# Four staging slots and an unsplit third key tile in a two-layer transformer kernel

### What is the reference?

```python
x = x + _layernorm(_L0_attn_ref(_layernorm(x), ...))     # window attention and latent attention
x = x + _layernorm(_L0_ffn_ref(_layernorm(x), ...))      # ternary weights
x = x + _layernorm(_L1_attn_ref(_layernorm(x), ...))
x = x + _layernorm(_L1_ffn_ref(_layernorm(x), ...))
...
def _L1_attn_ref(x, wqkv, wo, q_norm_w, k_norm_w):       # N_HEADS = 16, HEAD_DIM = 64
    q, k, v = to_heads(split(x @ wqkv.T))
    q, k = _rope(_rmsnorm(q, q_norm_w)), _rope(_rmsnorm(k, k_norm_w))
    attn = softmax(where(causal, q @ k.T * D ** -0.5, -inf))
    return (attn @ v) @ wo.T
def _L1_ffn_ref(hidden_states, gate_w, gate_up_w, down_w):
    gu = einsum('th,efh->etf', x, gate_up_w)             # E = 8, F = 512
    hact = up * gelu(gate)
    expert_out = einsum('etf,ehf->eth', hact, down_w)
    return einsum('eth,te->th', expert_out, combine)     # combine: weights of the best two
```

### What was edited?

Two more slots are taken from `stage` for the chunks behind the attention's; the chunks go round four slots, and each load waits for the split of the chunk that had the slot before it (or, for a new slot, for what used the memory). The third key tile (`WHOLE = 2`) keeps its exponentials and its values in fp32: one exponential instead of two, no subtraction, one fp32 product instead of three of bf16. The values are copied in three pieces and their low parts are made in two. Two of the buffers of the transposed output move from `stage` to `first_w`.

```diff
-OFF1 = (0, 1024, 2048, 1408)
+OFF1 = (0, 1024, 0, 1408)
-PIECES1 = ((0, 1024), (1024, 2048), (2048, 2560))
+PIECES1 = ((0, 1024), (1024, 2048))
+WHOLE = 2
+SPLIT_TILES = ((0, WHOLE), (WHOLE + 1, T))
...
+        v1w = vmem[:, :].rearrange("p (t h d) -> p t h d", t=T, h=H)[:, WHOLE]
...
-        aoT += [region2[:, 6656:7168], stage[:, 1, 0:512], stage[:, 1, 512:1024]]
+        aoT += [region2[:, 6656:7168], first_w[:, 1024:1536], first_w[:, 1536:2048]]
...
-        p1 = [a.bitcast(BF16).rearrange("p (k s) -> p k s", k=2) for a in (region2[:, 4096:6656], region[:, 8192:10752])]
+        p1f = (region2[:, 4096:6656], region[:, 8192:10752])
+        p1 = [a[:, 0:2048].bitcast(BF16).rearrange("p (k s) -> p k s", k=2) for a in p1f]
+        p1w = [a[:, 2048:2560] for a in p1f]
...
-        slots = (stage[:, 2, :], first_w[:, 0:1024])
-        slot_loaded = [sem("slot%d_loaded" % k) for k in range(2)]
+        slots = (stage[:, 2, :], first_w[:, 0:1024], stage[:, 1, :], stage[:, 0, :])
+        slot_loaded = [sem("slot%d_loaded" % k) for k in range(4)]
...
+        def slot_of(k):
+
+            return k % 2 if k < QKV_CHUNKS else (1, 0, 2, 3)[(k - QKV_CHUNKS) % 4]
+
+        def slot_user(k):
+
+            return [j for j in range(k) if slot_of(j) == slot_of(k)]
...
             for k in range(CHUNKS):
                 if k == 1:
                     sp.wait_ge(q0_ps, 2 * NG)
-                if k > 1:
-                    sp.wait_ge(split, k - 1)
-                sp.dma_start(slots[k % 2], staged_chunk(k)[1]).then_inc(slot_loaded[k % 2], 16)
+                if slot_user(k):
+                    sp.wait_ge(split, slot_user(k)[-1] + 1)
+                elif slot_of(k) == 2:
+                    sp.wait_ge(csq_set, 1)
+                elif slot_of(k) == 3:
+                    sp.wait_ge(b_z, 2 * PAIRS)
+                sp.dma_start(slots[slot_of(k)], staged_chunk(k)[1]).then_inc(slot_loaded[slot_of(k)], 16)
...
-                pool.wait_ge(slot_loaded[k % 2], 16 * (k // 2 + 1))
+                pool.wait_ge(slot_loaded[slot_of(k)], 16 * (len(slot_user(k)) + 1))
                 pool.wait_ge(high_loaded[kind], 16)
                 if k == QKV_CHUNKS + DOWN_CHUNKS:
                     pool.wait_ge(b_tr, 2 * PAIRS)
-                pool.tensor_tensor(lo, slots[k % 2], hi, ALU.subtract).then_inc(split, 1)
+                pool.tensor_tensor(lo, slots[slot_of(k)], hi, ALU.subtract).then_inc(split, 1)
...
             def high_values(p):
                 act.wait_ge(pj, 3 * p + 3)
-                act.copy(v1[:, :, 2 * p:2 * p + 2, 0, 0:HD1],
-                         bank(tile_bank(p, 2)).rearrange("p (t h d) -> p t h d", t=T, h=2))\
-                    .then_inc(v1_hi, 1)
+                src = bank(tile_bank(p, 2)).rearrange("p (t h d) -> p t h d", t=T, h=2)
+                act.copy(v1w[:, 2 * p:2 * p + 2, 0:HD1], src[:, WHOLE])
+                for t0, t1 in SPLIT_TILES:
+                    last = act.copy(v1[:, t0:t1, 2 * p:2 * p + 2, 0, 0:HD1], src[:, t0:t1])
+                last.then_inc(v1_hi, 1)
...
-                i, (a, b) = 3 * p + part, PIECES1[part]
+                i = 3 * p + part
+                if part == 2:
+                    act.wait_ge(sc1, i + 1)
+                    act.activation(p1w[p % 2].rearrange("p (h s) -> p h s", h=2), ps[:, slot1(i):slot1(i) + 2, 0:256],
+                                   ACT.Exp, scale=SCALE1).then_inc(e1, 1)
+                    return
+                a, b = PIECES1[part]
...
+            def unit_read(i):
+
+                q, part = divmod(i, 3)
+                if part == 2:
+                    pe.wait_ge(e1, 5 * q + 5)
+                else:
+                    pe.wait_ge(lo1, 2 * q + part + 1)
...
                 if i >= 2:
-                    pe.wait_ge(lo1, i - 1)
+                    unit_read(i - 2)
...
                     for j in range(qb + 1):
                         a = OFF1[j] + hh * (NEXT1[j]) + (qb - j) * P
+                        if j == WHOLE:
+                            last = mm(o, p1w[p % 2][:, a:a + P], v1w[:, h, :], start=False, stop=j == qb)
+                            continue
                         mm(o, part[:, 0, a:a + P], v1[:, j, h, 0, :], start=j == 0, stop=False)
...
             def low_values(p):
                 dve.wait_ge(v1_hi, p + 1)
-                dve.tensor_tensor(v1[:, :, 2 * p:2 * p + 2, 1, 0:HD1], heads_of(bank(tile_bank(p, 2))),
-                                  v1[:, :, 2 * p:2 * p + 2, 0, 0:HD1], ALU.subtract).then_inc(v1_lo, 1)
+                for t0, t1 in SPLIT_TILES:
+                    last = dve.tensor_tensor(v1[:, t0:t1, 2 * p:2 * p + 2, 1, 0:HD1],
+                                             heads_of(bank(tile_bank(p, 2)))[:, t0:t1],
+                                             v1[:, t0:t1, 2 * p:2 * p + 2, 0, 0:HD1], ALU.subtract)
+                last.then_inc(v1_lo, 1)
...
-                for p in now:
-                    low_weights(p, 2)
                 for p in last:
                     attention_rows(p, 1)
```

More of the change, by code:

```diff
@@ L421, in _ @@
             pool.wait_ge(mix_ready, len(GATE_PARTS))
-            pool.memset(v1[:, :, :, 0, HD1:HD1 + 1], 1.0)
-            pool.memset(v1[:, :, :, 1, HD1:HD1 + 1], 0.0).then_inc(v1_ones, 1)
+            for t0, t1 in SPLIT_TILES:
+                pool.memset(v1[:, t0:t1, :, 0, HD1:HD1 + 1], 1.0)
+                pool.memset(v1[:, t0:t1, :, 1, HD1:HD1 + 1], 0.0)
+            pool.memset(v1w[:, :, HD1:HD1 + 1], 1.0).then_inc(v1_ones, 1)
             pool.wait_ge(csq_set, 1)
@@ L1106, in values1 @@
                 if hh:
-                    pe.wait_ge(lo1, 3 * p + 3)
+                    pe.wait_ge(lo1, 2 * p + 2)
+                    pe.wait_ge(e1, 5 * p + 5)
                     pe.wait_ge(v1_lo, p + 1)
@@ L1527, in low_weights @@
                 i, (a, b) = 3 * p + part, PIECES1[part]
-                dve.wait_ge(e1, 2 * i + 2)
+                dve.wait_ge(e1, 5 * p + 2 * part + 2)
                 q = p1[p % 2][:, :, a:b].rearrange("p k (h s) -> p k h s", h=2)
```

### Where does the old version spend its time?

The page is one execution under the profiler, slowest core; times in us unless marked ns, Lnnn a source line. Parts: engine busy times, 40 slices in busy tenths (PEclk is TensorE's granted clock), DMA queues, the critical chain, the costliest instruction groups (busy, mean ns, idle before and its releaser), DMA issues.

```text
span 298.8 us, 7474 instructions; the slowest of 8 cores (291.9 to 298.8 us)
## 1 busy us (share of the span) xinstructions
PE 254.0 (85%) x3021; PEld 185.3 (62%) x3021; DVE 199.3 (67%) x471; ACT 172.4 (58%) x323; POOL 170.2 (57%) x154
## 2 busy tenths in 40 slices
PE   8699988998786758888789789998879899999970
PEld 3345656574343446556667657786358799999960
DVE  3666386448578766899999998653346855555545
ACT  1266955453240665898988986571026566666640
POOL 1515739940000499988797796757413465665551
PEclk9799999999999995899999999999978999999997
DMA  6992430499300000000000005556000000000001
GB/s 150 251 193 71 151 109 0 72 157 136 64 0 0 3 1 0 2 2 2 3 2 2 3 0 151 172 178 179 34 0 1 2 2 1 2 2 3 0 2 35
DMA packets 7474, 15.99 MB, mean 54 GB/s; under 512 B 2032, under 2 KB 4240, under 8 KB 7184
## 3 DMA queue, kind: packets, MB, share of 16 engines
q1 hardware_dynamic: 6576, 11.21, 13.0%
q0 software_dynamic: 432, 3.93, 8.3%
q10 hardware_dynamic: 432, 0.37, 0.5%
HBM read 19.18 MB, written 0.26 MB: 65 GB/s over the span
## 4 chain that ended last, share of the span: by engine, by line
PE 45%; DVE 20%; POOL 14%; issue 10%; ACT 7%; DMA 3%; POOLq 1%; DVEq 0%; ACTq 0%
PE ps L728 40%; POOL gu_b L351 5%; DVE mxw L1522 4%; POOL down_b L351 3%; DVE region L1530 2%; DVE bst L1253 2%; ACT ps L658 1%; DMA stage<-in_gu 1%; DMA x<-in_x 1%; POOL region L478 1%; POOL gu_b L453 1%; PE ps L1034 1%; POOL gu_b L458 1%; DVE ve L1506 1%; DVE x L1287 1%
## 5 line engine op out<-in xcount | busy, mean ns | idle before, releaser
L728 PE MATMUL ps<-region 128*128 128x256 bf16 (+7 forms) x428 | 53.0, 289 | 5.3 <-DVE mxw L1522 3.5
L478 POOL TENSOR_TENSOR region<-stage,region 128x512 bf16<-128x512 f32 x32 | 37.0, 1159 | 34.9 <-ACT region L713 34.7
L728 PE MATMUL ps<-xh,gu_b 128*128 128x256 bf16 x384 | 48.9, 281 | 0.0
L1624 DVE TENSOR_TENSOR stage<-region,ps 128x256 f32<-128x256 f32 x64 | 26.5, 420 | 26.5 <-ACT region L719 26.4
L728 PE MATMUL ps<-masks_b,ident_b 128*128 128x512 bf16 (+2 forms) x167 | 41.0, 353 | 3.4 <-DVE mv L1256 2.7
L728 PEld LDWEIGHTS ps<-xh,gu_b 128*128 128x128 bf16 x384 | 37.6, 101 | 4.7
L728 PEld LDWEIGHTS ps<-region 64*128 64x128 bf16 (+3 forms) x428 | 25.7, 98 | 18.6 <-DVE mxw L1522 5.0
L719 ACT ACTIVATE region<-ps 128x256 f32<-128x256 f32 x64 | 24.3, 384 | 19.8 <-PE ps L728 19.5
L728 PEld LDWEIGHTS ps<-masks_b,ident_b 128*128 128x128 bf16 x167 | 15.4, 99 | 21.6 <-issue 4.4
L1331 DVE TENSOR_REDUCE mxb<-ps 128x2 bf16<-128x512 f32 (+1 forms) x28 | 18.2, 687 | 15.3 <-PE ps L728 15.0
L728 PE MATMUL ps<-down_b,region 128*128 128x128 bf16 x384 | 26.5, 219 | 1.9 <-POOL region L478 1.9
(11 more groups left out here) (207 smaller groups left out, 491.5 us busy)
## 6 DMA issues: line engine op xcount, KB each, us to landing
gu_b<-in_gu POOLq DMA_DIRECT2D x1, 2048.0 KB, 17.6
first_w<-in_gu SPq DMA_DIRECT2D x4, 512.0 KB, 3.9
stage<-in_gu SPq DMA_DIRECT2D x4, 512.0 KB, 4.0
stage<-in_wqkv SPq DMA_DIRECT2D x2, 512.0 KB, 8.1
first_w<-in_down SPq DMA_DIRECT2D x2, 512.0 KB, 4.0
stage<-in_down SPq DMA_DIRECT2D x2, 512.0 KB, 4.1
down_b<-in_down POOLq DMA_DIRECT2D x1, 1024.0 KB, 15.4
wqkv_b<-in_wqkv POOLq DMA_DIRECT2D x1, 768.0 KB, 12.8
```

The source lines that it names most:

```text
L478: pool.tensor_tensor(h1[:, n % 4, 1, :], h1f[:, n % 4, :], h1[:, n % 4, 0, :], ALU.subtract)\
L728: return pe.matmul(o, l, r, start=start, stop=stop, skip_group_check=True)
L1624: dve.tensor_tensor(h1f[:, n % 4, 256 * half:256 * half + 256], gact[:, k % RING, :], ps[:, k % RING, 256:512], ALU.mult).then_inc(h1_read ...
```

### How long did it take before?

| | before |
|---|---|
| time, median of 3 runs | 301.11 us (300.97 to 301.98) |
| time of the profiled execution | 300.56 us |
| its span on the slowest core (core 3) | 298.8 us |
| spans of the eight cores | 291.9 to 298.8 us |
| PE / PEld busy | 254.0 us (85%) / 185.3 us (62%) |
| DVE / ACT / POOL busy | 199.3 us (67%) / 172.4 us (58%) / 170.2 us (57%) |
| DMA | 15.99 MB, mean 54 GB/s |

### Did it help?

Change in run time: -0.81%.

| | before | after |
|---|---|---|
| time, median | 301.04 us (300.94 to 301.98, 4 runs) | 298.32 us (298.19 to 298.82, 4 runs) |
| ratio | | 0.9919, 95% interval 0.9896 to 0.9942 |
| span of the profiled execution, slowest core | 298.8 us (core 3) | 296.6 us (core 1) |
| spans of the eight cores | 291.9 to 298.8 us | 293.6 to 296.6 us |
| PE / DVE / ACT busy | 254.0 / 199.3 / 172.4 us | 255.4 / 193.6 / 169.3 us |

The kernel became faster, by 2.7 us (2.4 us by the ratio), a third of the 8 us that were forecast. VectorE and ScalarE lost busy time as expected. TensorE's busy time rose by 1.4 us, although the stretch at half clock behind the loop is gone.

A forecast was written before the change was run, and what follows sets the result against it. The prediction took full VectorE to bound the attention loop, and the expert weights' low parts, split as transfers arrive, to bound behind it. 3.35 + 2.4 + 2.5 - 0.3, about 8 us, gave 293.0 us, range 289.0 to 297.0 us.

The forecast's parts named there:

- 3.35 us of TensorE idling: Behind the attention loop: TensorE's idling, exactly what the layer norm's inverse root came late, would go with four slots; 3.35 us.
- 2.4 us of half clock: Stretch behind the loop: with no idle time ahead the clock holds, so five busy microseconds at 0.51 shrink by about 2.4 us.
- 2.5 us of VectorE's work: Attention loop: one 0.683 us subtraction fewer per pair, some five pairs, up to 3.4 us; taken as 2.5 us.
- 0.3 us charged for fp32 products: TensorE: two fp32 products replace six bf16 per head, 0.29 against 0.21 us, at most 1.3 us; charged 0.3 us.
- The wait behind the loop: Expert-weight splits run back to back and end before the root is asked for, removing 3.35 us idling and 2.4 us half clock.
- Where that price falls: TensorE in the attention loop: the fp32 products' extra time, at most 1.3 us, would be mostly hidden until the loop's end.

### Why the forecast came out too large

The forecast was 293.0 us from four terms: 3.35 us of TensorE idling removed, 2.4 us of half clock removed, 2.5 us of VectorE's work removed in a full loop, and 0.3 us charged for fp32 products. Measured were 298.32 us, from 301.04 us.

The main cause of what was measured is two large effects of opposite sign. Four staging slots in place of two took 6.0 us off (alone, ratio 0.9802 against the kernel before). The third key tile, whose products became fp32, put 4.7 us back into the attention loop, 5.0 us for the products less 0.3 us for the lighter work of VectorE and ScalarE: the loop's period went from 10.73 to 11.36 us per pair of heads, and all eight pairs paid it, three of them behind the last period, where TensorE makes their values one after another. With each of those products made as a single bf16 one (the low parts left out) and all else kept, the period was 10.48 us and the kernel 2.2% faster than the change (ratios 0.970 and 0.9919). By time instead of by the loop's length, the tile's cost on top of the slots is the difference of the ratios, 0.9919 - 0.9802 or 3.5 us, with intervals wide enough for 1.5 to 5.5 us. The spans of the slowest cores, 298.8 and 296.6 us, add up as follows: 6.1 us less behind the loop, 4.7 us more in it, and 0.8 us less ahead of it. The last is spread and no part of the argument, as the mark from which the loop is timed here lies between 123.7 and 128.2 us over the cores of the six profiled kernels.

- **The wait behind the loop was right, in mechanism and size.** On the slowest core the splits of the expert weights ran without waiting once two more slots held transfers, the root of the layer norm was no longer queued behind them, and the 3.35 us of idling and the stretch at a granted clock of 0.51 went. 0.51 is the lower of the clock's two levels, 1.2 GHz of 2.4 GHz, and it came after TensorE had been idle; with no idle time ahead it was 1.00. Forecast for both 5.75 us, measured with the slots alone 6.0 us, and 5.8 us in the span of one core. The clock's term was a little small: it was read off one stretch of 5 us, and the next 5 us still had 0.81; from the transposes behind the loop to the end 80.3 us became 77.4 us, 2.9 us less where 2.4 us were forecast.
- **The price of the fp32 products was the step that failed.** The forecast charged 0.3 us for them in all; measured was about 0.63 us per pair, 5.0 us. I took the 48 fp32 matmuls of the output projection, 6.9 us in all, for 48 products. One fp32 product stands in the trace as two matmuls, each with its own weight load, so the 48 were 24 products. Counted so, the same row gives 2 x 2 x 6.9 / 48 = 0.575 us per head against 0.211 us for six bf16 products: 0.36 us more per head, where the chain shows 0.31 to 0.32 us and I had 0.08 us. The Trainium skill, page "FP8 and Floating Point Precision", section TensorE Precision Notes, states that true fp32 takes four passes through the array, of high and low halves; the trace agrees that a product is taken apart, as it shows two load and matmul pairs for each, at 288 ns a matmul against 193 ns, but four passes cannot be counted in it. The Trainium skill, page "TensorE: Matmul & The Clock Gate", section Weight-path perf modes, states that the fast weight load is for inputs other than fp32; the trace is in line with that, at 190 ns per load against 102 ns, and no run here separates the loads' share of the cost.
- **Where that price falls was the second half of the same step.** I took it as mostly hidden until the loop's end, as TensorE was busy only 8.47 us of 10. But the values of both heads are links of the chain that closes the loop, and the 0.32 and 0.31 us added to them came out whole, as 0.63 us per period.
- **The 2.5 us from VectorE did not come, but for 0.3 us.** VectorE was busy 9.85 us of 10, and I read that as the bound. With the same subtraction and exponential removed and the bf16 products kept in number, VectorE's busy time fell to 9.24 us and the period stayed at 10.73 us to the hundredth; only the loop's first step, which holds no values, became 0.27 us shorter. The subtraction ran beside TensorE's values, off the chain. The Trainium skill, page "Perfetto Trace Analysis", section Identifying the Most-Contended Engine, says to take the engine with the highest occupancy first. Here the measurement differs, and it decides: 0.6 us less of it in 10 us left the period as it was. A full engine and a closed chain of nearly the same length stood side by side here: 9.85 us in 10 are, by estimate, 10.6 us of VectorE's work in a period of 10.73 us. To shorten VectorE's work alone left the period as it was. What it would give to shorten the chain alone was not run; by that estimate it is 0.2 us per period at most.
- **The two parts do not add up.** The fp32 tile alone, with two slots, made the kernel 1.7 us faster (ratio 0.9944), although its loop was 4.7 us longer: the later end of the loop hid the wait that the slots remove. Once the slots had removed that wait, there was none left to hide behind, and the tile only cost.

### What carries over to other kernels?

Before you price a product from a row of the profile, divide the row's count by the products that the program issues: an fp32 product counted twice here, and cost as much as seven bf16 products of 65 columns, where it replaced three. In a software pipeline look at which pieces the chain of waits repeats in every period, not at which engine is fullest: work taken from the fullest engine left the period as it was, and 0.32 and 0.31 us added to two links of the chain made it 0.63 us longer. And measure two changes apart when one of them moves the end of a stage to which the other has tied a wait.

### What was not expected of the hardware?

- The trace shows an fp32 product 128x128 by 65 columns as two weight loads of 190 ns and two matmuls; between bf16 products it took 0.26 us by the difference of two runs.
- With four slots, 12 chunks of 512 KB were split back to back at about 2.1 us each on the slowest core, although every core makes the same loads: the transfers kept up. On the other cores single splits still waited, 0.5 us at most in the whole change and up to 1.5 us with the slots alone.
